# Two transformer layers on one core: input splits and second projections reordered, second causal mask moved to GpSimd

**Profiler page.** How to read it: one execution, slowest core, us unless ns; L and a number is a source line. 1 busy time by engine, 2 the same in 40 slices (tenths; PEclk the granted TensorE clock), 3 DMA queues, 4 the chain that set the end, 5 groups by cost and what they waited for, 6 DMA issues and landing times. The chain is left out here.

```text
span 768.6 us, 11962 instructions
## 1 busy us (share of the span) xinstructions
PE 711.6 (93%) x4458; PEld 516.5 (67%) x4462; DVE 590.8 (77%) x1110; ACT 393.6 (51%) x819; POOL 163.7 (21%) x179
## 2 busy tenths in 40 slices
PE   5999999899999899998999789989987889999997
PEld 2788878788888788787888668777624343434334
DVE  7579998889998789988899973765486967677603
ACT  1465455455543654555555442635452545666673
POOL 8004310352202143103311028243100000000000
PEclk8999999999999999999999999999999999999999
DMA  6000010100000100000000008006990000000001
GB/s 209 28 32 1 1 35 2 58 2 1 8 28 3 57 2 1 1 1 1 1 1 1 1 14 208 1 1 136 207 151 1 0 2 1 3 2 1 3 1 55
DMA packets 10921, 24.24 MB, mean 32 GB/s; under 512 B 1720, under 2 KB 3768, under 8 KB 10736
## 3 DMA queue, kind: packets, MB, share of 16 engines
q1 hardware_dynamic: 10400, 21.09, 11.1%
q0 software_dynamic: 464, 2.38, 1.5%
HBM read 21.56 MB, written 4.19 MB: 34 GB/s over the span
## 5 line engine op out<-in xcount | busy, mean ns | idle before, releaser
L827 ACT ACTIVATE pth<-ps 128x512 fp32r<-128x512 f32 x144 | 82.9, 597 | 89.0 <-PE ps L1434 68.2
L813 ACT ACTIVATE prob<-ps,nmin 128x128 f32<-128x128 f32 (+7 forms) x128 | 94.1, 743 | 47.2 <-DVE nmin L1062 46.6
L1198 DVE TENSOR_REDUCE low<-ps 128x1 f32<-128x512 f32 (+3 forms) x192 | 94.7, 550 | 24.9 <-PE ps L1321 24.5
L936 ACT ACTIVATE pt<-ps 128x512 f32<-128x512 f32 (+3 forms) x192 | 85.6, 494 | 54.3 <-PE ps L1321 53.1
L1021 DVE SCALAR_TENSOR_TENSOR w<-hit,lut_sb,w 128x576 f32<-128x576 bf16 x128 | 110.3, 862 | 1.5
L1073 DVE TENSOR_TENSOR ptl<-ps,pth 128x512 fp32r<-128x512 f32 x144 | 95.7, 683 | 15.2 <-ACT pth L827 15.1
L1062 DVE TENSOR_REDUCE nmin<-ps 128x1 f32<-128x640 f32 (+6 forms) x88 | 88.9, 1020 | 10.1 <-PE ps L1321 9.9
L673 POOL CAST oh<-on 128x512 fp32r<-128x512 f32 x32 | 27.8, 869 | 319.3 <-DVE on L1082 319.3
L1434 PE MATMUL ps<-ident,prob 128*128 128x128 f32 x576 | 81.8, 274 | 2.5 <-DVE ptl L1073 2.3
L1434 PEld LDWEIGHTS ps<-ident,prob 128*128 128x128 f32 x576 | 66.1, 140 | 14.4 <-DVE ptl L1073 6.8
L1321 PE MATMUL ps<-pth,vh 128*128 128x512 f32 x144 | 64.2, 446 | 3.9 <-DVE ptl L1073 2.4
(11 more groups left out here) (225 smaller groups left out, 1582.1 us busy)
## 6 DMA issues: line engine op xcount, KB each, us to landing
qs<-scratch SPq DMA_DIRECT2D x24, 128.0 KB, 10.1
ks<-scratch SPq DMA_DIRECT2D x24, 128.0 KB, 12.3
wq_st<-wqk SPq DMA_DIRECT2D x4, 640.0 KB, 4.1
idx_st<-idx SPq DMA_DIRECT2D x4, 576.0 KB, 4.6
wo_st<-wo SPq DMA_DIRECT2D x4, 512.0 KB, 3.4
acc<-x SPq DMA_DIRECT2D x2, 512.0 KB, 4.6
w_st<-w SPq DMA_DIRECT2D x1, 1024.0 KB, 5.5
out<-acc SPq DMA_DIRECT2D x4, 256.0 KB, 2.2
```

Of the source, the lines that this page charges most:

```text
L813: ins = act.activation(probabilities(i, h), unit_scores(i, h0)[:, k, :, :], ACT.Exp, scale=-1.0, bias=nmin[:, i % 2, h:h + 1], accum_out=s ...
L827: act.activation(pth[:, b % PT_RING, :], src, ACT.Copy).then_inc(tr_h, 1)
L936: act.activation(pt1[:, n % PT1_RING, 0:q1 - q0], ps[:, n % AHEAD, 0:q1 - q0], ACT.Exp, scale=-1.0).then_inc(b_e, 1)
L1198: dve.tensor_reduce(dst, ps[:, bank:bank + -(-width // BANK), :].rearrange("p b n -> p (b n)")[:, 0:width], AX_X, ALU.min).then_inc(a_min, 1)
```

**Old kernel.**

| what | value |
|---|---|
| median of 3 runs | 775.28 us |
| the profiled execution's own time | 770.52 us |
| its span in the profile | 768.6 us |
| granted TensorE clock, mean over the span | 0.989 |
| PE (TensorE matmul) busy | 711.6 us, 93% |
| DVE (VectorE) busy | 590.8 us, 77% |
| ACT (ScalarE) busy | 393.6 us, 51% |
| POOL (GpSimd) busy | 163.7 us, 21% |
| mask matmuls of the second pass, layer 1 | 128, from 621.0 to 753.3 us |

**Task.**

```python
x = L0_attn_x                                   # (1, 1024, 256)
xn = _layernorm(x, axis=-1)
x = x + _L0_attn_ref(xn, wq, wk, wv, wo) + _L0_ffn_ref(xn, lut, gate_idx, up_idx, down_idx)
xn = _layernorm(x, axis=-1)
x = x + _L1_attn_ref(xn, w_q, w_k, w_v, w_o) + _L1_ffn_ref(xn, router_w, ...)

# inside _L1_attn_ref
q = split_heads(x @ w_q); k = split_heads(x @ w_k); v = split_heads(x @ w_v)
scores = jnp.einsum('bhqd,bhkd->bhqk', q, k) * scale
causal = jnp.tril(jnp.ones((s, s), dtype=bool))
scores = jnp.where(causal, scores, -jnp.inf)
probs = jax.nn.softmax(scores, axis=-1)
attn = jnp.einsum('bhqk,bhkd->bhqd', probs, v)
attn = attn.transpose(0, 2, 1, 3).reshape(b, s, D_MODEL)
return attn @ w_o
```

**Change tried.** Start: GpSimd splits the first q and k weights only once the first half of the input is normalised, and the v weights once the second half is. TensorE runs 18 and then 6 matmuls on constants, around the first transposes, instead of 14 ahead of them. The transposes of the second half go behind the second projection instead of the first.

Second projections: the banks of the twelve chunks and the order of ScalarE's and VectorE's steps are new; the copies of the second half of the input go ahead of the parts of k and q still outstanding, and TensorE waits for the bf16 copy of the input only where it needs that bank.

Second attention: the mask matmul on the 128 diagonal units and its constant are gone. GpSimd writes zeros over the non-causal corner of the exponentials, four heads at once, eight times in a group, and the product with the values of such a quad is issued two units later.

```diff
...
@@ -420,7 +420,20 @@
         NU, NQ = len(UNITS), len(QUADS)
         HALF_DONE = [max(n for n, (j, c) in enumerate(QUADS) if c == half) for half in range(HALVES)]
         AHEAD = 3
+        LATE = 2
         OT_AFTER = (HALF_DONE[0] + 1) * HG + 3
+        def is_diagonal(j, c):
+            return j * P >= c * BANK
+        DIAGONALS = [n for n, (j, c) in enumerate(QUADS) if is_diagonal(j, c)]
+        WEIGH_AT = [n * HG + HG - 1 + (LATE if n in DIAGONALS else 0) for n in range(NQ)]
+        def weighs_at(g, u):
+            before = [(g - 1, n) for n in range(NQ) if g > 0 and WEIGH_AT[n] == NU + u]
+            return before + [(g, n) for n in range(NQ) if WEIGH_AT[n] == u]
         def query_cols(j, c):
@@ -530,7 +543,8 @@
         XT_BANKS = ((4, 5, 6, 7), (4, 5, 2, 3))
         LN_AT = 2
-        WARM = 14
+        WARM = (18, 6)
+        SECOND_AT = 2
         def rows0(it):
             return P if it < IT0 - 1 else LAST0
@@ -543,9 +557,20 @@
         V1 = [("v", t, t + 1) for t in range(0, TT, 2)]
         CHUNKS1 = QK1[:2 * KT] + V1[:VCHUNKS // 2] + QK1[2 * KT:] + V1[VCHUNKS // 2:]
         SECOND_HALF = CHUNKS1.index(QK1[2 * KT])
+        BANKS1 = (4, 5, 6, 7, 0, 1, 4, 5, 2, 3, 6, 7)
+        BANK1_USER = {}
+        for c_, b_ in enumerate(BANKS1):
+            same = [m for m in range(c_) if BANKS1[m] == b_]
+            if same and CHUNKS1[same[-1]] in QK1:
+                BANK1_USER[c_] = QK1.index(CHUNKS1[same[-1]]) + 1
         def chunk1_bank(c):
-            return (4 + c) % 8
+            return BANKS1[c]
+        MIDDLE_AFTER = {2 * KT - 1: (0, 1), 2 * KT: (2,), 2 * KT + 1: (3,)}
+        for c_ in range(2 * KT + 1, 2 * KT * HALVES):
+            MIDDLE_AFTER[CHUNKS1.index(QK1[c_])] = (c_ - 1,)
+        MIDDLE_AFTER[CHUNKS1.index(V1[VCHUNKS // 2])] = (2 * KT * HALVES - 1,)
         LAST_PART = [[QK1.index((s, mt, HALVES - 1)) for mt in range(KT)] for s in "qk"]
@@ -625,16 +650,13 @@
             pool.memset(ident[:], 0.0).then_inc(s_pool, 1)
             pool.memset(identb[:], 0.0).then_inc(s_pool, 1)
             pool.memset(maskb[:], 0.0).then_inc(s_pool, 1)
-            pool.memset(maskt[:], 0.0).then_inc(s_pool, 1)
             pool.iota(iota_i[:], [[0, TT], [1, E]], base=0, channel_multiplier=0).then_inc(s_pool, 1)
-            pool.wait_ge(s_pool, 5)
+            pool.wait_ge(s_pool, 4)
             for m in (ident, identb):
                 pool.affine_select(out=m[:], in_=m[:], compare_op=ALU.not_equal, fill=1.0, base=0,
                                    pattern=[[-1, P]], channel_multiplier=1).then_inc(s_const, 1)
             pool.affine_select(out=maskb[:], in_=maskb[:], compare_op=ALU.is_ge, fill=BIG, base=0,
                                pattern=[[-1, P]], channel_multiplier=1).then_inc(s_const, 1)
-            pool.affine_select(out=maskt[:], in_=maskt[:], compare_op=ALU.is_ge, fill=BIG, base=0,
-                               pattern=[[1, P]], channel_multiplier=-1).then_inc(s_const, 1)
             pool.memset(w0[:], 0.0).then_inc(s_pool, 1)
             def split_qk(g, piece):
@@ -683,8 +705,10 @@
                     if g < G - 1 and g % PAIR == 1 and u == 0:
                         split_wv(g // PAIR + 1)
+            pool.wait_ge(s_xn, TT // 2)
             for piece in range(QK_PIECES):
                 split_qk(0, piece)
+            pool.wait_ge(s_xn, TT)
             split_wv(0)
             for g in range(G):
                 group(g)
@@ -738,7 +762,7 @@
             pool.wait_ge(s_vz, 2)
             pool.wait_ge(p1_h, len(CHUNKS1))
-            for g in range(G1):
+            def group_values(g):
                 if g >= 2:
                     pool.wait_ge(b_v, (g - 1) * NQ)
@@ -746,6 +770,22 @@
                                  v1[:, :, g * (HG * HD1):(g + 1) * (HG * HD1)].rearrange("p t (h d) -> p t h d", h=HG)
                                  ).then_inc(s_vg, 1)
+            def keep_causal(g, quad):
+                first = g * NU + quad * HG
+                pool.wait_ge(b_e, first + HG)
+                slots = pt1[:, first % PT1_RING:first % PT1_RING + HG, 0:P]
+                pool.affine_select(out=slots, in_=slots, compare_op=ALU.is_ge, fill=0.0, base=0,
+                                   pattern=[[0, HG], [1, P]], channel_multiplier=-1).then_inc(b_m, 1)
+            for g in range(PAIR):
+                group_values(g)
+            for g in range(G1):
+                for k, quad in enumerate(DIAGONALS):
+                    keep_causal(g, quad)
+                    if k == 1 and PAIR <= g + 1 < G1:
+                        group_values(g + 1)
         @block.scalar
         def _(act):
             def root(n):
@@ -754,18 +794,25 @@
                 act.wait_ge(s_var, n + 1)
                 act.activation(ln[:, 1, tiles], ln[:, 0, tiles], ACT.Sqrt).then_inc(s_sd, 1)
-            def transposed(layer, half):
-
-                cols = half_cols(half)
+            def large_input(layer, half):
                 for kt in range(KT):
                     c = half * KT + kt
                     act.wait_ge(s_xt, layer * KT * HALVES + c + 1)
-                    act.activation(xh[:, kt, cols], ps[:, XT_BANKS[layer][c], :], ACT.Copy).then_inc(s_xth, 1)
+                    act.activation(xh[:, kt, half_cols(half)], ps[:, XT_BANKS[layer][c], :],
+                                   ACT.Copy).then_inc(s_xth, 1)
+            def rounded_input(half):
+                for kt in range(KT):
+                    act.wait_ge(s_xtl, KT * HALVES + half * KT + kt + 1)
+                    act.activation(xb[:, kt, half_cols(half)], ps[:, XT_BANKS[1][half * KT + kt], :],
+                                   ACT.Copy).then_inc(s_xb, 1)
+            def transposed(layer, half):
+                large_input(layer, half)
                 if layer == 1:
-                    for kt in range(KT):
-                        act.wait_ge(s_xtl, layer * KT * HALVES + half * KT + kt + 1)
-                        act.activation(xb[:, kt, cols], ps[:, XT_BANKS[layer][half * KT + kt], :],
-                                       ACT.Copy).then_inc(s_xb, 1)
+                    rounded_input(half)
             root(0)
             transposed(0, 0)
...
@@ -870,8 +917,6 @@
                                diff[:, k % 2, :], ACT.Copy).then_inc(p1_mid, 1)
             for c, (side, a_, b_) in enumerate(CHUNKS1):
-                if c == 2 * KT:
-                    transposed(1, 1)
                 act.wait_ge(p1, c + 1)
                 src = ps[:, chunk1_bank(c), :]
                 if c == 0:
@@ -885,9 +930,12 @@
                     parts, scale = (part_q, -SCALE1) if side == "q" else (part_k, 1.0)
                     ins = act.activation(parts["H"][:, a_, half_cols(b_)], src, ACT.Copy, scale=scale)
                 ins.then_inc(p1_h, 1)
-                if c > 0 and CHUNKS1[c - 1] in QK1:
-
-                    middle_part(QK1.index(CHUNKS1[c - 1]))
+                if c == 2 * KT - 1:
+                    large_input(1, 1)
+                for k in MIDDLE_AFTER.get(c, ()):
+                    middle_part(k)
+                if c == 2 * KT:
+                    rounded_input(1)
             for half in range(HALVES):
...
@@ -1158,9 +1204,12 @@
                 dve.scalar_tensor_tensor(out=diff[:, c % 2, :], in0=ps[:, chunk1_bank(at), :], scalar=scale,
                                          in1=parts["H"][:, mt, half_cols(half)],
                                          op0=ALU.mult, op1=ALU.subtract).then_inc(p1_diff, 1)
-                if c >= 1:
+                if c == 1:
+                    transposed(1, 1)
+                if c % (2 * KT) > 0:
                     last_part(c - 1)
-            last_part(2 * KT * HALVES - 1)
+                if c % (2 * KT) == 2 * KT - 1:
+                    last_part(c)
             def by_expert(n):
@@ -1337,12 +1386,16 @@
                                            xn[:, t, kt * P:(kt + 1) * P], ident[:])
                     ins.then_inc(s_xt, 1)
-            pe.wait_ge(s_const, 4)
-            for n in range(WARM):
-
-                mm(ps[:, n % 4, :], identb[:], identb[:].rearrange("p (a k) -> p a k", a=1).broadcast_to([P, 4, P]),
-                   True, True)
+            pe.wait_ge(s_const, 3)
+            def keep_clock(n):
+                for k in range(n):
+                    mm(ps[:, k % 4, :], identb[:],
+                       identb[:].rearrange("p (a k) -> p a k", a=1).broadcast_to([P, 4, P]), True, True)
+            keep_clock(WARM[0])
             transpose_input(0, 0)
+            keep_clock(WARM[1])
             def project(g, c):
                 chunk = CHUNKS[c]
@@ -1465,7 +1518,7 @@
             pe.wait_ge(s_xtl, KT)
             for c in range(PROJECTIONS):
-                if c == 1:
+                if c == SECOND_AT:
                     transpose_input(0, 1)
                 if c == PROJECTIONS // 2:
                     pe.wait_ge(s_xtl, KT * HALVES)
@@ -1520,9 +1573,10 @@
```

(30 more changed lines are left out.)

**After the run.** New time over old: 0.9936, so faster.

The changed kernel took 771.57 us (median of 20 executions, 762.96 to 777.02); the kernel before took 774.94 us (20 executions, 771.01 to 782.13). The ratio is 0.9936, with a 95% interval of 0.9907 to 0.9966: 0.64% faster, about 5 us, and less than a third of what was forecast. (It leaves disturbed executions out, so it is not the ratio of the two medians, which is 0.9957.)

The account below looks back on a forecast made before the run. The prediction took TensorE as the bound, in the second attention wherever a first pass runs alongside. Gains of 8.5 (second attention), 3.5 (second projections) and 4 us (start) made 16 off 775.28, near 759, leaned to 758; range 749 to 769.

Parts of the forecast that it names:

- What bounds the second attention: Second attention: TensorE sets the pace beside a first pass, 32.49 of 35 us busy; masks removed there give 10 us.
- The size of a mask: Second attention: each removed mask matmul counts about 0.1 us, from 262 matmuls in 32.49 us, 0.124 us apiece.
- The charge for the selection: Second attention: 3 us charged for GpSimd's selection delay, TensorE waiting a little at narrow units and at the last quad.
- The clock: Granted clock: counted as a gain inside the 3.5 us of the second projections and the 4 us of the start.
- The second projections: Second projections: TensorE idles 3.35 us behind the second input half; the new order gains 3.5 us, clock effect included.
- The start: Kernel start: later GpSimd split and second projection ahead of the transposes return about 4 us, clock included.
- The way to the other side: Second attention: selections share SBUF with VectorE and come late; TensorE waits 0.7 us at 32 diagonal quads, 22 us more, 780 us.

**Why the prediction was wrong.**

It forecast 758 us, 749 to 769, faster by over 2% with a chance of 0.52; the time is 771.57 us, 0.64% faster. The main cause of the measured outcome: the third part, moving the mask of the second attention from TensorE to GpSimd, was to give 8.5 us and costs 0.6% by itself (779.8 us alone, ratio 1.0062), since VectorE's row minima and not TensorE's work set the pace there. It gives back part of the 1.0% that the new start and the new second projections gain (766.22 us with them alone, ratio 0.9901).

- **What bounds the second attention: the failed step.** The prediction took TensorE as the pace wherever a first pass runs beside the second, since it was busy 32.49 of 35 us, and counted 10 us for masks in three groups. With all 128 masks left out and nothing added, the time did not measurably move (ratio 0.9991, interval 0.9949 to 1.0033): a group of four heads shrank from 36.52 to 35.81 us, 0.7 us where 3.2 were counted. With VectorE's minima halved on top it shrank to 32.51 us and the kernel took 761.12 us. VectorE's minima and the small steps behind them close each group; TensorE, with less to do, waited longer for them (1.55 us instead of 1.32).
- **The size of a mask.** 0.1 us each was worked out from the mean of all matmuls. The trace has the next matmul 0.06 us behind a mask, the 128 columns at full clock with a little on top. This is also what the Trainium skill states ("TensorE: Matmul & The Clock Gate", section "Wait — 56ns, not 53.3ns?"): 55.6 ns from start to start for 128 columns. So 128 masks were 128 x 0.06 = 7.7 us of issue at most. Leaving them out took 3.1 us off the way from the first transposes of row minima (group 0) to the end, in one traced execution of each kernel.
- **The charge for the selection.** 3 us were charged for its delay. With the clock held by idle matmuls in the waits, the way from group 0's row transposes to the end was 6.0 us longer than with the masks simply left out; with the third part alone, at a nearly full clock, it was 6.3 us longer. A selection itself was cheaper than estimated, 0.634 us instead of 1, and TensorE waited for one only once. So the cost seems to lie in when the products come. One effect is plain in the trace: products over 384 columns moved from ahead of TensorE's wait for the row minima to behind it, and the wait became 2.01 us. Another is that ScalarE waited longer for finished products (7.5 us ahead of its copies, 1.3 before). How the 6.0 us divide among such effects is not shown.
- **The clock, left out of the sum for this stage.** The granted clock of the second attention fell from 1.00 to 0.90, 0.95, 0.95 and 0.89, and to 0.50 (1.2 GHz) behind a wait of 2.01 us in a stretch where TensorE was busy 2.75 and 2.98 of 4 us. Eight idle matmuls in each such wait kept it at 1.00 there and took 6.5 us off that part of the profiled execution; in the times it shows as 768.22 us against 771.57, with overlapping intervals. By the Trainium skill (same page, section "What's actually happening") activity releases the throttle and the gate follows how busy the array has lately been; the changed kernel's trace agrees, since the clock fell behind thin stretches and stayed up once they were filled. With the third part alone the same wait of 2.01 us was followed by a dip in one of three places, so the loss differs from execution to execution. The prediction had counted the clock only as a gain.
- **The second projections: right at their place.** 3.5 us were forecast, 4.6 us measured between the first FFN matmul of layer 0 and the router; TensorE's idle time in 504 to 518 us went from 3.35 to 0.24 us. But the routed FFN behind them then took 2.1 us longer, at a clock of 0.90 and 0.94, so 2.5 us were left. That this loss belongs to the first two parts is shown by the kernel with them alone, which lost 2.2 us there.
- **The start: right.** About 4 us were forecast; the first FFN matmul of layer 0 comes 3.5 us earlier in the traces of the two kernels, and at 444.6 instead of 450.3 and 450.4 us in kernels that have the first two parts alone and the old start. A 128x4 step on VectorE that took 1.21 us beside a subtraction of GpSimd takes 0.16 us, the steps from it to the end of the second half's normalisation take 3.0 us instead of 5.7, and the clock of the first 20 us is 1.00 where it was 0.83. The Trainium skill ("SBUF — State Buffer", section "SBUF: two separate sides") says that the two engines share one port pair under an exclusive lock, taken for a whole instruction, when VectorE reads two SBUF inputs and GpSimd reads SBUF too; the 1.21 us fit that: the step ended at 15.81 us, and the subtraction of 1.28 us on GpSimd at 15.79.
- **The way to the other side.** It was put as waits of 0.7 us at each of 32 diagonal quads (four heads of one block of keys), because the selections share SBUF with VectorE and come late. TensorE waited for a selection only once, 1.1 us, and VectorE was not held up: its minima over 512 columns took 682 ns in the changed kernel and 684 before. The third part was indeed slower by itself, but the masks gained little at VectorE's pace, and the late products and at times the clock cost more than that.

**What to carry to other kernels.**

A busy share of 93% on TensorE does not say that it sets the pace: look at who closes the stage. Here each group ended with TensorE waiting 1.32 us for VectorE, and work taken off TensorE only lengthened that wait. Work on TensorE that leaves longer waits in a thin stretch can cost clock: compare the granted clock in short windows around every wait, before and after, and put idle matmuls into the wait as a test. A change of several parts is best timed part by part: here a gain of 1.0% hid a loss (0.6% by itself).

**What the runs showed of the hardware.**

- One program ran between 762.96 and 777.02 us, with mean granted clocks from 0.996 to 0.969; one profiled execution of each kernel would have shown the change as 0.4% slower.
- In the changed kernel a wait of 2.01 us in a thinly filled stretch was followed by windows of 4 us at a granted clock of 0.50, 0.57 and 0.50 in its three places. With the third part alone the same wait was followed by such a window (0.57) in one of three. Waits of 1.32 us (before) and 1.55 us (masks left out) at the same place were followed by none in the profiled executions.
- Two small VectorE steps of the same kind can take 1.21 and 0.16 us: the long one ran beside a GpSimd subtraction of 1.28 us and ended with it.
- GpSimd's affine selection over 128x512 float32 values took 0.634 us each, 32 times, within 0.001 us.
